# A decoder layer on one core: the inner rows are turned by the DMA engines instead of TensorE, and the down products stand further on

## What was changed

For tiles 0 to 4 ScalarE issues one `dma_start_transpose` from `hqi` to a new buffer `hidI` in SBUF, and in the next pass copies `hidI` to `hidT` as bf16 in two halves. The 16 TensorE transposes of these tiles are gone; tiles 5 and 6 keep theirs. In `both`, TensorE's down products stand behind the scores of the first half and the turning of `q3i`. The transposes of `q3i` wait for `yT_ready` instead of `hidT_ready`.

```diff
+        r_st.back()
+        hidI = r_st.at("hidI", [P, KI, P], I16)
...
                 if prev:
-                    pe.wait_ge(hidT_ready, 2 * f)
-                elif f == 0:
-                    pe.wait_ge(yT_ready, 3)
+                    pe.wait_ge(yT_ready, 2 * f + 3)
...
                 turn_p(b)
-                turn_hid(f - 1, 1, psT)
-                down(f - 1, bank[5])
                 scores(b + 1, 0, 0, KD - 1)
                 turn_q3(f, True)
                 scores(b + 1, 0, KD - 1, KD)
+                down(f - 1, bank[5])
                 for c in range(NC):
                     gate_up(f, c)
                 pv(b)
                 scores(b + 1, 1, 0, KD // 2)
                 turn_y(b)
                 scores(b + 1, 1, KD // 2, KD)
-                turn_hid(f, 0, bank[3])
                 xv(b - 1)
...
+            def move_hid(f):
+
+                act.wait_ge(hqi_ready, f + 1)
+                act.wait_ge(hidT_ready, 2 * f)
+                act.dma_start_transpose(hidI[:, :, 0:ROWS[f]], hqi[0:ROWS[f], :]).then_inc(hid_moved, 16)
+
+            def moved_hid(f):
+                n = ROWS[f]
+                act.wait_ge(hid_moved, 16 * (f + 1))
+                if f > 0:
+                    act.wait_ge(down_mm, f)
+                for half in range(2):
+                    part = slice(half * KI // 2, (half + 1) * KI // 2)
+                    act.activation(hidT[:, part, 0:n], hidI[:, part, 0:n], ACT.Copy).then_inc(hidT_ready, 1)
+
             def both(b, f):
                 p_hi(b)
-                copy_hid(f - 1, 1, psT)
+                moved_hid(f - 1)
                 ctx_rows_hi(b)
...
                 scale_y(b)
                 y_hi(b)
+                move_hid(f)
                 if b < B - 2:
-                    copy_hid(f, 0, bank[3])
                     softmax(b + 1)
                 else:
                     ctx_rows_hi(b + 1, (0,))
                     softmax(b + 1)
-                    copy_hid(f, 0, bank[3])
                     ctx_rows_hi(b + 1, (1, 2))
...
             b, f, last = B - 1, NT - 2, NT - 1
             turn_p(b)
-            turn_hid(f - 1, 1, psT)
             down(f - 1, bank[5], 0, KI // 2)
...
-                    dve.wait_ge(hid_turned, 2 * f)
+                    dve.wait_ge(hid_moved, 16 * f)
                 dve.tensor_scalar(hqi[0:n, :], hid[0:n, :], hsc[0:n, :], None, ALU.mult).then_inc(hqi_ready, 1)
```

More of the change, by code:

```diff
@@ L322, in decoder_layer @@
         hqi_ready_a = sem("hqi_ready_a")
+        hid_moved = sem("hid_moved")
         hid_turned = sem("hid_turned")
@@ L812, in turn_hid @@
                 pe.wait_ge(*((hqi_ready_a, f - NT + 3) if half == 1 and f >= NT - 2 else (hqi_ready, f + 1)))
-                if half == 1 and f < NT - 2:
-                    pe.wait_ge(yT_ready, 2 * (f + 2) + 1)
                 for i in range(KI // 2):
@@ L880, in _ @@
             pv(2)
-            turn_q3(0, False)
+            turn_q3(0, True)
             gate_up(0, 0)
@@ L887, in _ @@
             xv(1)
-            turn_hid(0, 0, bank[3])
             for b in range(3, B - 1):
@@ L1071, in round_second @@
                 act.wait_ge(hsc_ready, f + 1)
-                act.wait_ge(hid_turned, 2 * f)
+                act.wait_ge(*((hid_moved, 16 * f) if f == NT - 2 else (hid_turned, 2)))
                 act.activation(hqi[0:n, I // 2:I], src[0:n, I // 2:I], ACT.Copy, scale=hsc[0:n, :]).then_inc(hqi_ready_a, 1)
             def copy_hid(f, half, at):
-                act.wait_ge(hid_turned, 2 * f + half + 1)
+                act.wait_ge(hid_turned, 2 * (f - NT + 2) + half + 1)
                 n = ROWS[f]
@@ L1143, in _ @@
             softmax(3)
-            copy_hid(0, 0, bank[3])
+            move_hid(0)
             for b in range(3, B - 1):
@@ L1497, in round_first @@
                 dve.wait_ge(hsc_ready, f + 1)
-                dve.wait_ge(hid_turned, 2 * f)
+                dve.wait_ge(*((hid_moved, 16 * f) if f == NT - 2 else (hid_turned, 2)))
                 dve.tensor_scalar(hqi[0:n, 0:I // 2], src[0:n, 0:I // 2], hsc[0:n, :], None, ALU.mult).then_inc(hqi_ready, 1)
```

## The computation

```python
x = x + gated_scan(layernorm(x), Wg, Wv, Wd)              # recurrent along the 100 rows
x = x + softmax(q @ (ctx Wk^T)^T / sqrt(512), mask) @ (ctx Wv^T)
def _act_quant(x):
    scale = 127.0 / clip(max(abs(x), axis=-1), 1e-05)
    return clip(round(x * scale), -128, 127) / scale
gate = silu(act_quant(h) @ wq(w_gate).T)                  # h = layernorm(x); inner width 2048
up = act_quant(h) @ wq(w_up).T
x = x + act_quant(gate * up) @ wq(w_down).T               # wq: weights to -1, 0, 1 times a scale
```

## Where the time went without the edit

| | |
|---|---|
| three runs | 302.68, 302.74, 303.83 us (median 302.74) |
| profiled execution | 302.71 us, its span 300.7 us |
| PE busy | 277.0 us (92%) |
| DVE busy | 226.0 us (75%) |
| ACT busy | 148.0 us (49%) |
| POOL busy | 101.4 us (34%) |
| chain that ended last | PE 72%, DVE 14%, ACT 5%, issue 5%, DMA 2% |
| granted PE clock | full speed throughout |

### Its profile

How to read it: one execution, slowest core, us unless ns; L and a number is a source line. 1 busy time by engine, 2 the same in 40 slices (tenths; PEclk the granted TensorE clock), 3 DMA queues, 4 the chain that set the end, 5 groups by cost and what they waited for, 6 DMA issues and landing times.

```text
span 300.7 us, 4090 instructions
## 1 busy us (share of the span) xinstructions
PE 277.0 (92%) x1462; PEld 205.2 (68%) x1464; DVE 226.0 (75%) x476; ACT 148.0 (49%) x233; POOL 101.4 (34%) x74
## 2 busy tenths in 40 slices
PE   0999999999999999898998899899989999998884
PEld 0589999999996875455576577568647667664552
DVE  1779788998885796216598996996997887729981
ACT  1446597722854333243347436535744744515561
POOL 2105560002001000041443951971873590900620
PEclk9999999999999999999999999999999999999999
DMA  7999990086079944456520408407234410010001
GB/s 202 387 328 381 368 398 12 1 299 261 0 268 323 354 173 160 146 180 198 191 90 30 129 17 270 140 5 259 51 115 157 139 37 0 0 32 1 0 2 61
DMA packets 23138, 46.36 MB, mean 154 GB/s; under 512 B 1306, under 2 KB 9498, under 8 KB 22094
## 3 DMA queue, kind: packets, MB, share of 16 engines
q1 hardware_dynamic: 23118, 46.11, 45.7%
HBM read 44.47 MB, written 1.64 MB: 153 GB/s over the span
## 4 chain that ended last, share of the span: by engine, by line
PE 72%; DVE 14%; ACT 5%; issue 5%; DMA 2%; POOL 2%; SPq 0%; DVEq 0%; ACTq 0%
PE bank L566 10%; PE bank L568 9%; PE bank L567 9%; PE bank L805 9%; PE bank L754 5%; PE bank L828 5%; PE psS L722 5%; PE psS L566 4%; PE psS L567 4%; PE psS L568 4%; DMA w_k<-in_Wk 2%; PE bank L576 2%; DVE hid L1438 2%; DVE hid L1433 1%; PE psS L585 1%
## 5 line engine op out<-in xcount | busy, mean ns | idle before, releaser
L512 POOL TENSOR_TENSOR ctxT_lo<-ctxT_raw,ctxT_hi 128x1448 fp32r<-128x1448 f32 (+1 forms) x10 | 32.8, 3283 | 57.7 <-ACT ctxT_hi L1000 57.7
L519 POOL TENSOR_TENSOR ctx_lo<-ctx_raw,ctx_hi 128x1536 fp32r<-128x1536 f32 (+2 forms) x15 | 36.3, 2452 | 12.0 <-ACT ctx_hi L1007 12.0
L1056 ACT ACTIVATE tt<-bank,col 112x512 f32<-112x512 f32 (+1 forms) x26 | 17.9, 687 | 28.5 <-PE bank L805 27.4
L805 PE MATMUL bank<-w_gate,h3T 128*112 128x512 bf16 (+1 forms) x103 | 26.7, 381 | 3.8 <-DVE hid L1438 2.9
L805 PE MATMUL bank<-w_up,h3T 128*112 128x512 bf16 (+1 forms) x104 | 26.7, 379 | 0.0
L828 PE MATMUL bank<-w_down,hidT 128*112 128x512 bf16 (+1 forms) x111 | 25.5, 380 | 1.1 <-ACT hidT L1080 1.0
L566 PE MATMUL bank<-hT_hi,w_lo 128*128 128x400 f32 x64 | 22.6, 353 | 0.0
L568 PE MATMUL bank<-hT_hi,w_hi 128*128 128x400 f32 x64 | 22.1, 345 | 0.0
L567 PE MATMUL bank<-hT_lo,w_hi 128*128 128x400 f32 x64 | 22.1, 345 | 0.0
L805 PEld LDWEIGHTS bank<-w_gate,h3T 128*112 128x112 bf16 (+1 forms) x104 | 12.2, 124 | 14.2 <-DVE hid L1438 4.6
L828 PEld LDWEIGHTS bank<-w_down,hidT 128*112 128x112 bf16 (+1 forms) x112 | 13.5, 125 | 10.2 <-ACT hidT L1080 1.2
(11 more groups left out here) (206 smaller groups left out, 738.6 us busy)
## 6 DMA issues: line engine op xcount, KB each, us to landing
ctx_raw<-in_ctx_rows SPq DMA_DIRECT2D x7, 1280.0 KB
ctxT_raw<-in_ctx_cols SPq DMA_DIRECT2D x7, 724.0 KB, 4.7
ctxT_raw<-in_ctx_cols SPq DMA_DIRECT2D x7, 720.0 KB, 9.1
raw<-in_w_gateT SPq DMA_DIRECT2D x1, 4096.0 KB, 21.5
raw<-in_w_downT SPq DMA_DIRECT2D x1, 4096.0 KB, 14.9
w_down<-in_w_upT SPq DMA_DIRECT2D x2, 1024.0 KB, 22.5
raw_rest<-in_w_upT SPq DMA_DIRECT2D x2, 1024.0 KB, 22.5
x<-in_x SPq DMA_DIRECT2D x2, 672.0 KB, 10.1
```

The costliest lines, as they stand in the source:

```text
L512: pool.tensor_tensor(ctxT_lo[:, :, t0:t1], ctxT_raw[:, :, t0:t1], as_f32(ctxT_hi[:, :, t0:t1]), ALU.subtract).then_inc(ctxT_ready[hf], 1)
L519: pool.tensor_tensor(ctx_lo[par][0:r, j0:j1, :], ctx_raw[par][0:r, j0:j1, :], as_f32(ctx_hi[0:r, j0:j1, :]), ALU.subtract).then_inc(ctx_re ...
L805: mm = pe.matmul(gu_bank(f, c)[i][0:n, :], h3T[:, k, 0:n], w[:, k, c * 512:(c + 1) * 512], start=(k == 0), stop=(k == KD - 1))
L1056: act.activation(tt[c % 2][0:n, :], gu_bank(f, c)[0][0:n, :], ACT.Tanh, scale=sg[par][0:n, :]).then_inc(t_ready, 1)
```

## Forecast, written ahead of the run

TensorE and VectorE handing work to each other in four steady passes was taken as the bound: 302.7 + 14.8 - 1 = 316.5, plus 1 us for late transfers, gives 317.5 us, range 310 to 326.

## Measured

Slower: a run takes 9.6% more time than it did.

The kernel after takes 333.42 us (four runs, 329.58 to 335.33) against 302.75 us before (four runs): ratio 1.0958, 95% interval 1.0894 to 1.1023. Ratios and intervals here are taken over the runs in the faster of the chip's two states (three of these four; 335.33 us was a slow one), so they aren't quotients of the medians. By the medians that is 30.7 us slower. The forecast was slower, 317.5 us, range 310 to 326: the direction came out, and half of the loss was missing.

The account below looks back on a forecast made before the run.

Parts of the forecast that it names:

- Taking the down products out of the hole: TensorE's wait while VectorE makes PT_lo and q3i, filled by sixteen down products; moving them delays the residual add 3.7 us a pass.
- allowance for late transfers: 1 us added to the 316.5 us sum for transposing transfers that land late.
- What follows the residual add keeps its length: On VectorE and TensorE, the distance from residual add to third gate product stays 4.77 us; everything behind moves along.
- The clock stays full: Granted clock in the four passes; the prediction states no term or size for it.
- The transfer lands after 6 to 10 us: 448 KB transposing transfer beside context loads: lands before the moved down products, delays ScalarE where it has room.
- a much slower transfer: A transposing transfer much slower than 6 to 10 us would add to the loss; no size given.
- The removed transposes save about 1 us in all: Sixteen TensorE transposes a tile: first eight win under 0.2 us a pass, second eight only about 0.45 us in tile 5.
- The 0.45 us expected in the pass of tile 5: TensorE's second eight transposes stand in the same hole; removing them brings about 0.45 us in tile 5's pass only.
- The other side: Score and down products hide each other's waits; only transposes' TensorE time, about 1 us a tile, saved: about 298 us; faster 0.05.

## Afterwards

### Why the forecast had the direction and missed half of the loss

**The main cause.** The change replaces 16 TensorE transposes a tile, about 1 us of TensorE, with a transposing transfer of 448 KB (512 KB in tile 3) that goes out right behind the load of the context rows (1280 KB). Beside that load (tiles 1 to 3) it holds ScalarE's queue for 5.6 to 7.2 us and lands after 11.6 to 14.6 us; in tiles 0 and 4, with nothing beside it, it holds the queue 1.3 to 1.4 us and lands after 4.0 to 4.1 us. With a plain transfer of the same rows at the same place, which leaves the turning out, the kernel took 315.3 us instead of 333.4. With the transposing one kept, and the context columns loaded ahead of it and the rows only after it, 317.7 us. So the transposing transfer meeting the context rows makes some 16 to 18 of the 30.7 us. The other 12 to 15 us remain in both of these kernels, and what they still have of the change is chiefly the new place of the down products. With that move as the only change the kernel took 322.0 against 303.2 us.

The timelines show where it goes. In each of the four passes VectorE goes from x2 (its sum with the attention result, where the feed-forward part of a tile begins) to the residual add behind the down products, and from there to the next x2. Against the kernel before, in us, summed over the four passes:

| kernel | x2 to residual add | residual add to next x2 | sequence 7 | all else | sum |
|---|---|---|---|---|---|
| only the down products moved | +13.9 | +5.8 | 0.0 | +0.6 | +20.3 |
| after, with a plain transfer | +14.7 | -3.6 | +0.9 | +1.9 | +13.9 |
| after, context rows loaded behind the transfer | +14.9 | -3.6 | +3.0 | +0.5 | +14.7 |
| after | +29.3 | -2.1 | +1.3 | +2.4 | +30.9 |

The 14.5 us by which the kernel after exceeds the two above it in the first column stand in the three passes whose transfer met the load: from x2 to the residual add they took 15.34, 14.06 and 15.88 us, against 10.24, 10.38 and 10.30 with the plain transfer. In the first pass, whose transfer met nothing, it is 10.81 against 10.58.

The views of the transfers of the kernel after, first from the issue of tile 1's rows to where TensorE stopped, then from there to the landing (queue, packets, MB, share of 16 engines), show how it goes:

```profile
q1 hardware_dynamic: 569, 1.16, 96.7%
q10 hardware_dynamic: 22, 0.01, 0.6%
```

```profile
q1 hardware_dynamic: 672, 1.00, 55.8%
q10 hardware_dynamic: 1802, 0.45, 46.3%
```

For the first 4 us the context loads (q1) have the engines, and 22 packets of the turned rows (q10) pass. The turned rows need 1824 packets of some 250 bytes (0.46 MB / 1824), where the plain transfer of the same rows needed 128. That the many small packets are what the load pushes back was not tested.

**Taking the down products out of the hole delays VectorE's residual add by 3.7 us a pass, 14.8 us in four: right.** Moved alone, they let the residual add wait 3.5 to 3.7 us in each of the four passes, and it came 13.9 us later in all; with the plain transfer 14.7 us, with the context rows loaded behind the transfer 14.9 us. That the forecast's whole sum before its allowance for late transfers, 316.5 us, is also what these last two kernels took (315.3 and 317.7 us) is partly luck: in them a gain of 3.6 us behind the residual add, which the forecast hadn't, stands against losses in sequence 7 and at the end.

**What follows the residual add keeps its length: wrong, in either direction.** It was taken over as 4.77 us from the trace before. In it stands qs_lo on VectorE, a subtraction of 128 x 400 elements that took between 0.57 and 4.39 us in these kernels. It took 2.2 us in the three passes before that have it. With the down products moved alone it took 2.8 to 3.9 us; in the kernel after, where ScalarE waits for the turned rows before it rounds the context and so GpSimd starts later, 1.3 to 2.3 us; with the plain transfer 0.9 to 1.7 us, which is 3.0 of the 3.6 us gained there. That it hangs on what GpSimd does beside it was seen, not tested. The effects of the two parts of the change therefore don't add up: moved alone the down products cost 20.3 us, and with the plain transfer beside them 13.9.

**The clock stays full: assumed without a word, and wrong.** The granted clock was 1.00 in every pass before. In the kernel after it was 0.94, 0.90, 0.89 and 0.84 in the four passes. In the second of them TensorE sat idle 4.13 us for the softmax, and in the windows from 192 to 196 us the granted clock was 0.50, that is 1.2 GHz; the six transposes behind the hole took 1.26 us instead of 0.68. The Trainium skill, "TensorE: Matmul & The Clock Gate", Part 1, says that TensorE goes back to 1.2 GHz when idle and runs at 2.4 GHz when kept busy; the trace agrees. With the down products moved alone, a stretch of 73 matmuls on the path took 15.09 us at a mean clock of 0.89 instead of 13.39 us.

**The transfer lands after 6 to 10 us, delays ScalarE only where it has room, and costs 1 us in all: the step that failed.** It was sized from an ordinary context load of 720 KB, which lands after 9.1 us. The median landing was 11.6 us and the longest 14.6 us, and the cost was 14.5 us up to the residual adds alone, 16 to 18 us in the time of the kernel. The forecast named a much slower transfer as a danger, but put nothing on it. The forecast also put nothing on the issue, which held ScalarE's queue up to 7.2 us with the softmax behind it. The hold is not the deeper cause: with the same transfer issued by SyncE the softmax was on time and the kernel took 337.7 us. TensorE then waited 3.3 to 3.8 us for the rows in three passes, made the down products at a low clock (6.43 us instead of 3.66 in one pass), and the residual add waited up to 9.8 us for them.

The Trainium skill, "Advanced Engine Details and Errata", section "X-Bar Transpose (TRN2)", says that transposing DMAs are as fast as regular ones on this chip. Alone, the trace about agrees: 4.0 us to landing for the transposing transfer of tile 4, 3.6 us for the plain one in its place. Beside the context loads it doesn't: 14.6 us against 9.0 us in tile 1. The measurement decides here.

**The removed transposes save about 1 us in all: small, as forecast, and hardly seen.** The transposes of the first half stood ahead of a product that waited for yT_lo anyway. No run isolates them, but in the kernel after the stretch that had them, from the third gate product to the next x2, took 13.32 us instead of 13.39 in the second pass. The 0.45 us expected in the pass of tile 5 (sequence 7) didn't come: there TensorE waited 2.14 us for hidT, and the stretch took 14.74 us instead of 13.39.

**The other side** (the waits hide each other and about 298 us result) didn't occur in any run: of the kernels with the new place of the down products the fastest took 315.3 us.

### What to carry to other kernels

Work that fills a hole in the busiest engine is worth its place: before moving it, look which engine's next instruction in order waits for its result. Here that cost 3.7 us a pass. A transfer from one part of the chip's own memory to another should be priced beside what the DMA engines carry at that moment, and its issue as an instruction of the queue it stands in; put it ahead of a big load rather than behind it (317.7 instead of 333.4 us here). When loads are held back for it, check what stands behind them in the same queue (7.2 us for late columns here).

### What the runs showed of the hardware

- A transposing transfer of 448 KB held the issuing queue 1.3 to 1.7 us on idle DMA engines and 5.6 to 8.6 us behind a context load (512 KB in the longest), on ScalarE's queue and on SyncE's. The plain transfer held ScalarE's queue 0.5 to 0.6 us in both cases.
- The transposing transfer moved in 1824 packets of about 250 bytes, at 192 to 233 GB/s through most of tile 4's transfer with nothing beside it; in the second pass of the kernel after, the two queues together fell to 107 GB/s between 188 and 190 us with the engines' share at 1.29 (the share is made of the packets' times and can exceed 1).
- The same VectorE subtraction of 128 x 400 elements (qs_lo) took 0.57 us in a gap of GpSimd and 2.81 us (202.39 to 205.20) beside a GpSimd instruction that ran from 201.53 to 204.76. It ended 0.44 us after that instruction. These are two observations, not a rule.
- The granted clock fell to 0.50 after holes of very different length: after TensorE had been idle 4.13 us in the kernel after, and after 1.76 and 1.94 us with the down products moved alone. The last stretch of the kernel, where the program is the same, took 31.8 us at a clock of 0.93 after and 30.2 us at 1.00 before. That is 1.6 us of the loss, and of the six other kernels only the one with the plain transfer showed it. What tips it was not found.
